# Preparation of attention by halves of a batch, with the second batch's preparation carried into the first unit of attention

**Profiler page.** How to read it: one execution, slowest core, us unless ns; L and a number is a source line. 1 busy time by engine, 2 the same in 40 slices (tenths; PEclk the granted TensorE clock), 3 DMA queues, 4 the chain that set the end, 5 groups by cost and what they waited for, 6 DMA issues and landing times.

```text
span 587.4 us, 10190 instructions
## 1 busy us (share of the span) xinstructions
PE 512.0 (87%) x2770; PEld 313.2 (53%) x2770; DVE 380.7 (65%) x1106; ACT 305.5 (52%) x755; POOL 251.1 (43%) x426
## 2 busy tenths in 40 slices
PE   2999689999999999999798699999976869999990
PEld 1555344545545445445345363453433758999990
DVE  7351578678778788788387658887832355555563
ACT  2723146737737647648435643575662445666650
POOL 7342046355354354454154114566520026777451
PEclk9975589999999999999699889999988779999996
DMA  5059926927928928437506520558322001253123
GB/s 169 18 136 287 322 43 145 166 51 169 155 55 191 138 62 193 93 67 171 131 1 156 122 56 1 124 131 327 99 65 71 1 15 37 65 146 122 34 70 119
DMA packets 55223, 66.47 MB, mean 113 GB/s; under 512 B 20896, under 2 KB 39328, under 8 KB 55040
## 3 DMA queue, kind: packets, MB, share of 16 engines
q1 hardware_dynamic: 52160, 60.55, 42.9%
q0 software_dynamic: 2496, 5.13, 2.6%
q10 hardware_dynamic: 512, 0.13, 0.1%
HBM read 23.04 MB, written 16.95 MB: 68 GB/s over the span
## 4 chain that ended last, share of the span: by engine, by line
PE 64%; DVE 15%; DMA 9%; issue 6%; ACT 3%; SPq 3%; POOL 0%; DVEq 0%; ACTq 0%; POOLq 0%
PE bank L1410 12%; PE bank L1445 11%; PE bank L1431 9%; PE bank L1650 5%; DMA stack<-mrow 4%; PE bank L1338 4%; DVE m L1014 4%; DVE bank L1019 3%; PE bank L1642 3%; PE bank L1342 2%; PE bank L1629 1%; DMA stack<-content 1%; ACT probs L789 1%; PE bank L1454 1%; PE bank L1631 1%
## 5 line engine op out<-in xcount | busy, mean ns | idle before, releaser
L789 ACT ACTIVATE probs<-bank 128x512 f32<-128x512 f32 (+3 forms) x384 | 171.5, 492 | 137.7 <-PE bank L1431 135.1
L1410 PE MATMUL bank<-stack 120*128 120x512 f32 (+2 forms) x384 | 152.7, 407 | 17.7 <-DVE m L1019 8.1
L1431 PE MATMUL bank<-stack 121*128 121x512 f32 (+2 forms) x384 | 152.2, 424 | 6.6 <-DMA stack<-mrow 3.6
L678 POOL TENSOR_SCALAR_AFFINE_SELECT probs<-probs 128x128 f32<-128x128 f32 x256 | 73.4, 299 | 141.7 <-ACT probs L789 139.1
L1410 PEld LDWEIGHTS bank<-stack 120*128 120x128 f32 x384 | 75.1, 196 | 101.3 <-DVE m L1019 40.6
L1014 DVE TENSOR_REDUCE m<-bank 128x1 f32<-128x512 f32 x128 | 88.1, 688 | 20.7 <-PE bank L1410 19.9
L1431 PEld LDWEIGHTS bank<-stack 121*128 121x128 f32 x384 | 71.8, 193 | 52.8 <-ACT probs L789 30.7
L1019 DVE CUSTOM_DVE_ANT_0 bank<-bank,mask 128x128 f32<-128x128 f32 (+3 forms) x128 | 62.5, 506 | 32.7 <-PE bank L1410 31.8
L1445 PE MATMUL bank<-probs,vals 128*9 128x512 f32 (+3 forms) x768 | 82.5, 508 | 0.1
L1019 DVE CUSTOM_DVE_ANT_0 bank<-bank,mask,m 128x128 f32<-128x128 f32 (+3 forms) x128 | 71.0, 555 | 16.6 <-PE bank L1410 8.5
L1259 DVE TENSOR_TENSOR hid<-bank,sg 128x352 f32<-128x352 f32 x46 | 24.1, 524 | 34.4 <-ACT sg L906 28.6
(11 more groups left out here) (170 smaller groups left out, 731.7 us busy)
## 6 DMA issues: line engine op xcount, KB each, us to landing
stack<-rot_kh SPq DMA_DIRECT2D x64, 128.0 KB, 2.4
stack<-rot_qh SPq DMA_DIRECT2D x64, 128.0 KB, 2.4
stack<-content SPq DMA_DIRECT2D x16, 384.0 KB
stack<-rot_kl SPq DMA_DIRECT2D x32, 128.0 KB, 2.4
content<-probs SPq DMA_DIRECT2D x8, 512.0 KB, 5.4
stack<-rot_ql SPq DMA_DIRECT2D x32, 128.0 KB, 2.4
gu_in<-gate_up SPq DMA_DIRECT2D x8, 352.0 KB, 5.9
content<-probs SPq DMA_DIRECT2D x8, 256.0 KB, 5.5
```

The costliest lines, as they stand in the source:

```text
L678: pool.affine_select(out=tri_p, in_=tri_p, compare_op=ALU.is_ge, fill=0.0, base=0, pattern=[[1, P]], channel_multiplier=-1).then_inc(maske ...
L789: act.activation(probs[c][:, j, p_off(c, kt):p_off(c, kt) + width], ST[(before(c, j) + kt) % len(ST)][:, at:at + width], ACT.Exp, scale=SC ...
L1410: pe.matmul(MX[n % len(MX)][:, 0:width], qs[p][0:QK, j, q0:q0 + P], ks[p][0:QK, j, k0:k0 + width], start=True, stop=True).then_inc(mx_done, 1)
L1431: pe.matmul(ST[n % len(ST)][:, 0:width], ks[p][0:QK + 1, j, P * kt:P * kt + P], qs[p][0:QK + 1, j, q0:q0 + width], start=True, stop=True). ...
```

**Old kernel.**

- time, median of 3 runs (us): 587.63 (585.24 to 589.8)
- profiled execution's own time (us): 589.2
- its span (us): 587.4
- TensorE busy: 512.0 us, 87%
- VectorE (DVE) busy: 380.7 us, 65%
- ScalarE (ACT) busy: 305.5 us, 52%
- GpSimd (POOL) busy: 251.1 us, 43%

**Reference program.**

```python
kv_c = x @ W_kv                                             # x is the layer norm of the input; rank 32
kv_c = kv_c * rsqrt(mean(kv_c * kv_c, -1) + EPS) * g_kv
q_c = x @ W_q                                               # rank 64
k_content, v, q_content = heads(kv_c @ W_kdec), heads(kv_c @ W_vdec), heads(q_c @ W_qdec)
k_rope, q_rope = rope(heads(x @ W_krope)), rope(heads(q_c @ W_qrope))
q, k = concat([q_content, q_rope], -1), concat([k_content, k_rope], -1)
scores = where(causal, einsum("bhqd,bhkd->bhqk", q, k) * scale, -inf)
out = einsum("bhqk,bhkd->bhqd", softmax(scores, -1), v).transpose(0, 2, 1, 3).reshape(B, T, H * DH) @ W_o
x = x + out
x = x + moe(layernorm(x))                                   # 8 experts, 2 chosen per token, inner width 352
```

**Modification.** The preparation no longer takes all four chunks through each stage. Chunk 0 (batch 0's first half) goes through all stages, then chunk 1. Of batch 1's chunks 2 and 3, transposes, key latents and mean squares are done among the first 13 maximum chunks, the rest in slots of unit 0 (`BESIDE`), one piece of a chunk in every second slot. Unit 0's stacks are filled from SBUF by halves: six rotary DMAs and six content DMAs a half, the latter issued by ScalarE; units 1 to 7 load content from DRAM as before, each of whose parts is now written once and is laid out by unit. The low half of the query latents is made by VectorE out of PSUM (the weight `W_q` stands twice in `w_qkv`, so that the product fills both halves of the partitions) where it was made by GpSimd and moved by DMA. Content of the queries is a product of split weights in two reduced matmuls. GpSimd normalises chunks 2 and 3. The row of ones of the stacks comes by DMA.

TensorE's new order of work before and in unit 0:

```diff
-            pe.wait_ge(vsd, NT)
-            pe.wait_ge(ks_ones, 1)
+            pe.wait_ge(consts, 7)
+            turn_tokens(0)
+            pe.wait_ge(ld_wqkv, 16)
+            latents(0)
+            keys(0)
+            pe.wait_ge(ld_wr, 32)
+            project(0, 0, ROPE_BANK[0])
+            project(0, 1, ROPE_BANK[1])
+            mean_squares(0)
...
+            project(0, 2, ROPE_BANK[2])
+            project(0, 3, ROPE_BANK[3])
+            root_rows(0)
...
+            content_q(0)
...
+            content_k(0)
+            turn_tokens(1)
+            latents(1)
+            pe.wait_ge(kvc_ok, 1)
+            keys(1)
+            project(0, 4, ROPE_BANK[4])
+            pe.wait_ge(qcl_ok, 2)
+            project(0, 5, ROPE_BANK[5])
+            pe.wait_ge(kvc_ok, 2)
+            mean_squares(1)
+            pe.wait_ge(wk_free, 3)
+            project(0, 6, ROPE_BANK[6])
             for n in range(LEAD):
                 m, k = chunk_of(n)
+                if n < 2:
+
+                    pe.wait_ge(wk_free, 5 + n)
                 max_chunk(0, m, k)
-
+                if n == 1:
+                    pe.wait_ge(wk_free, 4)
+                    project(0, 7, ROPE_BANK[7])
+                if n == 3:
+                    root_rows(1)
+                if n == 4:
+                    pe.wait_ge(conl[1], 1)
+                    content_q(1)
+                if n == 5:
+                    pe.wait_ge(conl[0], 1)
+                    content_k(1)
+                if n == 6:
+                    value_rows(0)
+                if n == 7:
+                    value_rows(1)
+                if n == 8:
+                    pe.wait_ge(conl[1], 2)
+                    turn_tokens(2)
+                if n == 10:
+                    pe.wait_ge(conl[0], 2)
+                    turn_tokens(3)
+                if n == 11:
+                    pe.wait_ge(wk_free, 8)
+                    keys(2)
+                if n == 12:
+                    keys(3)
...
+            pe.wait_ge(vsd, 2)
+            mean_squares(2)
```

The pieces of unit 0, and the first fill of the stacks:

```diff
+        BESIDE = [("qq", 2), ("qq", 3), ("rb", 2), ("rb", 3), ("con_q", 2), ("con_k", 2), ("con_q", 3), ("con_k", 3),
+                  ("val", 2), ("val", 3)]
...
+        BESIDE_LOW = {(1, 3): (1, 2), (2, 0): (0, 2), (2, 3): (1, 3), (3, 0): (0, 3)}
...
+        def beside(u, s, k, after):
+
+            at = SLOTS * s + k - 1 - after
+            if u == 0 and at >= 0 and at % 2 == 0 and at // 2 < len(BESIDE):
+                return BESIDE[at // 2]
+            return None, 0
...
+            def first_rotary(i):
+
+                a, c = HALVES[0][i]
+                for lo, k in ([(0, 0), (0, 2), (1, 1)], [(0, 0), (0, 1), (1, 2)])[a]:
+                    sp.wait_ge((h_ready, l_ready)[lo], i + 1)
+                    sp.dma_start((ks, qs)[a][0][R * k:R * k + R, :, CH * c:CH * c + CH].bitcast(F32),
+                                 rot[a][lo][:, CH * c:CH * c + CH].bitcast(F32)).then_inc(ld_rot0[c], 16)
...
+            def first_content(a, c, lo):
+
+                act.wait_ge((conh, conl)[lo][a], c + 1)
+                for k in ([(0, 2), (1,)], [(0, 1), (2,)])[a][lo]:
+                    act.dma_start((ks, qs)[a][0][3 * R + DH * k:3 * R + DH * k + DH, :, CH * c:CH * c + CH].bitcast(F32),
+                                  (con_h, con_l)[lo][a][c][0:DH * HG, :].bitcast(F32)).then_inc(ld_con0[c], 16)
...
-            def load_latents(i):
-
-                sp.wait_ge(qcl_ok, i + 1)
-                c = slice(CH * i, CH * i + CH)
-                sp.dma_start(qcT[RQ:2 * RQ, c].bitcast(F32), qcl[:, c]).then_inc(ld_qc[i // NC], 16)
...
+            def latents_low(i):
+                c = slice(CH * i, CH * i + CH)
+                dve.wait_ge(qch_ok, i + 1)
+                dve.tensor_tensor(out=qcT[RQ:2 * RQ, c], in0=QQ_BANK[i][RQ:2 * RQ, :],
+                                  in1=qcT[RQ:2 * RQ, c].bitcast(F32), op=ALU.subtract).then_inc(qcl_ok, 1)
```

In a query's first products, the waits change in this way:

```diff
+                if k == 0 and j == 0 and u == 0:
+                    pe.wait_ge(ld_con0[c], 96)
+                    pe.wait_ge(ld_rot0[c], 96)
+                if k == 0 and c == 0 and u > 0:
                     if j == 0:
-                        pe.wait_ge(ld_con[p], 32 * (u // 2 + 1))
-                    pe.wait_ge(ld_stk[p][j], 96 * (u // 2 + 1))
+                        pe.wait_ge(ld_con[p], 64 * ((u + 1) // 2))
+                    pe.wait_ge(ld_stk[p][j], 96 * ((u + 1) // 2))
```

More of the change, by code:

```diff
@@ L214, in block_kernel @@
         inside("yc_1", "probs1")
+        one = sb("one", [1, CH], F32R, at=home["oT"][0])
+        at = home["probs1"][0]
+        con_h = [[sb(f"con_h{a}{i}", [P, CH], F32R, at=at + 4 * CH * (20 + 2 * a + i)) for i in range(2)]
+                 for a in range(2)]
+        con_l = [[sb(f"con_l{a}{i}", [P, CH], F32R, at=at + 4 * CH * (13, 14, 15, 24)[2 * i + a]) for i in range(2)]
+                 for a in range(2)]
+        wqdh = sb("wqdh", [2 * RQ, P], F32R, at=at + 4 * CH * 10)
+        wqdl = sb("wqdl", [RQ, P], F32R, at=at + 4 * CH * 10 + 4 * P)
+        inside("con_l11", "probs1")
         attT, x2T = [r1[:, :], attT1[:, :]], [r1[:, :], x2T1[:, :]]
@@ L269, in block_kernel @@
         ld_wr = sem("ld_wr")
+        ld_rot0 = [sem(f"ld_rot0{c}") for c in range(NC)]
+        ld_con0 = [sem(f"ld_con0{c}") for c in range(NC)]
         wk_full = sem("wk_full")
@@ L346, in block_kernel @@
         at = NT * D
[L347 to L355, removed]
+        ones = flat[:, at:at + RKV]
@@ L356, in block_kernel @@
+        stats = flat[:, at + P:at + P + 6 * NT].rearrange("p (t c) -> p t c", c=6)
+        mv = flat[:, at + 2 * P:at + 2 * P + 2 * NT].rearrange("p (t c) -> p t c", c=2)
         flat = probs[1][:, :, :].rearrange("p j c -> p (j c)")
         xn = flat[:, 0:4 * CH].rearrange("p (t c) -> p t c", c=D)
+        conc = [flat[:, CH * a:CH * a + CH] for a in range(2)]
         kvc = flat[:, 4 * CH:8 * CH]
-        kvq = flat[:, 8 * CH:12 * CH]
+        kvq = flat[:, 8 * CH:10 * CH]
+        at = 10 * CH + 2 * P
@@ L368, in block_kernel @@
-        val_bank = [bank[4], bank[5], bank[0], bank[1]]
+        kv = slice(RQ, RQ + RKV)
+        T_BANK = [bank[i] for i in (0, 0, 3, 4)]
+        QQ_BANK = [bank[i] for i in (1, 1, 5, 5)]
+        KV_BANK = [bank[i] for i in (2, 2, 7, 3)]
+        MS_BANK = [bank[i] for i in (5, 2, 2)]
+        RB_BANK = [bank[i] for i in (5, 2, 5, 5)]
+        ROPE_BANK = [bank[i] for i in (3, 4, 6, 7, 0, 1, 6, 7)]
+        CON_BANK = [[bank[i] for i in (4, 4, 5, 5)], [bank[i] for i in (3, 3, 5, 5)]]
+        VAL_BANK = [bank[i] for i in (5, 2, 5, 5)]
@@ L449, in store_att @@
                              att[:, c, :, :]).then_inc(att_st[c], 16)
-            for j in range(HG):
-                load_rotary(0, j, 0)
+            first_rotary(0)
+            first_rotary(1)
             store_content(0)
[L454 to L457, removed]
+            first_rotary(2)
             sp.wait_ge(wk_full, 8)
             load_rot(1)
[L460 to L464, removed]
+            first_rotary(3)
+            store_content(1)
             def load_slots(b, i):
@@ L607, in low_weights, with later_norm, content_low @@
                                    op=ALU.subtract).then_inc(wql_ok, 1)
[L609 to L614, removed]
-            low_weights(0)
[L617 to L624, removed]
+            def later_norm(i):
+                pool.wait_ge(rrd, i + 1)
+                for t in range(4 * i, 4 * i + 4):
+                    pool.tensor_scalar(xn[:, t, :], xs[:, t, :], mv[:, t, 0:1], rstd[:, t:t + 1],
+                                       ALU.subtract, ALU.mult).then_inc(xn_late, 1)
+            def content_low(a, i):
+                pool.wait_ge(conc_ok[a], i - 1)
+                pool.tensor_tensor(out=con_l[a][i % 2][:, :], in0=conc[a],
+                                   in1=con_h[a][i % 2][:, :].bitcast(F32), op=ALU.subtract).then_inc(conl[a], 1)
+            low_weights(0)
+            pool.wait_ge(wqdh_ok, 1)
+            pool.tensor_tensor(out=wqdl[:, :], in0=wqd[0:RQ, :], in1=wqdh[0:RQ, :].bitcast(F32),
+                               op=ALU.subtract).then_inc(wqdl_ok, 1)
+            rotary_sum(0, 0)
+            rotary_low(0, 0)
+            rotary_sum(0, 2)
+            rotary_low(0, 2)
+            later_norm(2)
+            rotary_sum(0, 3)
+            rotary_low(0, 3)
+            later_norm(3)
             low_weights(1)
@@ L699, in _, with roots @@
         def _(act):
-            act.wait_ge(consts, 8)
-            for i in range(4):
+            act.dma_start(wqkv, w_qkv).then_inc(ld_wqkv, 16)
+            act.dma_start(wkr[:, :, :], w_kr[:, :, 0:P]).then_inc(ld_wr, 16)
+            act.dma_start(wqd, w_qdec).then_inc(ld_w, 16)
+            act.dma_start(wkd[kv, :], w_kdec).then_inc(ld_w, 16)
+            act.dma_start(wvd[kv, :], w_vdec).then_inc(ld_w, 16)
+            act.dma_start(gkv[kv, :], g_kv).then_inc(ld_w, 16)
+            act.wait_ge(consts, 2)
```

(174 more changed lines are left out.)

300 lines of the change are left out of this document (163 added, 137 removed).

**Predicted.** The prediction took the un-overlapped start before unit 0, and TensorE inside unit 0, as the limits. Earlier first maximum, longer lead and batch 1's products in unit 0 summed as 587.6 - 32 + 8 + 8 = 571.6 us; forecast 571, range 561 to 582.

**Effect.** New time over old: 1.0822, so slower.

The change made the kernel slower: 636.11 us median (632.65 to 636.81, 4 runs) against 587.46 us (585.24 to 589.8, 4 runs) on the same chip, a ratio of 1.0822 with a 95% interval of 1.0771 to 1.0872. The profiled execution spans 634.8 us where the one before spans 587.4 us.

What follows compares the result with a forecast made beforehand.

Steps and rivals of the forecast that it cites:

- Units 1 to 7 stay as they are: Units 1 to 7, after unit 0: predicted to stay as they are, as do the experts, with no term in the sum.
- Unit 0 pays 8 us for batch 1's remaining products: Unit 0: batch 1's latents, root rows, content and values add about 8 us of TensorE at full clock, all paid back.
- Unit 0 has no room: Inside unit 0: TensorE is the limit, busy 14.97 of 15 us at full clock, so added products are paid in full.
- The first maximum at about 31 us: Start, before unit 0: first product of maxima 22 to 25 us after the first normalisation, 32 us earlier than before.
- The lead takes 17 us: The 13 maximum chunks before the first score: 17 us instead of 9, 8 more, for the work moved in.
- The gain of the start: Start up to unit 0's first score: predicted at about 48 us, 24 us earlier than the 71.95 us before.
- The way to a slower end that was named: Lead and unit 0: in-order hand-overs stall TensorE at half clock, giving 595 us; slower by over 1% had chance 0.05.

**Why the prediction was wrong.**

The main cause: the change lays two sets of data out anew, and both new layouts slow their DMAs. (1) The rotary rows of a unit lie feature by feature, so each load of a head reads every fourth partition. Put alone into the kernel before, this made it 4.8% slower (ratio 1.0476, 1.039 to 1.0562): a 128 KB load landed in 3.8 to 4.3 us in place of 2.4. (2) The content is stored into DRAM with an outermost dimension of 4 and keeps only some 4 of 16 DMA engines busy (4.2 packets in flight, share 0.26). ScalarE waited 12.8 us for it in unit 0. With both undone in the changed kernel its ratio to the kernel before went from 1.0822 to 1.0158.

The path by which the slower rotary loads reach TensorE in units 1 to 7 of the changed kernel: it stood idle for 36.6 us in place of 22.5. A unit's first product waited for the rotary load itself (5.9 us in place of 0.8), and scores waited for the 2 KB rows of maxima, sent while these loads run (11.8 in place of 3.0). The other 5.4 us are busy time, at a mean clock of 0.94 in place of 0.97. With neighbouring partitions restored in these units alone the wait for the rotary load is gone, TensorE is idle for 24.5 us and its mean clock is 0.99. The share of the rows of maxima is not settled: with both layouts undone the scores still waited 10.5 us for them, and these units were nevertheless 15.9 us shorter.

All stretches below are of single profiled executions. Those of the experiments come from other chips, on which the kernel before is some 12 us (for the run with batch 1's products ahead of unit 0: 7 us) longer in all.

Step by step:

- "Units 1 to 7 stay as they are" was, together with unit 0's price, the step that failed. They took 339.8 us in place of 320.3 (+19.5). With neighbouring partitions restored in these units alone they took 317.0 us. The diff shows the stride in one line (`j:P:HG`). Bytes, rows and issues of these loads are the same, and neither the description of the change nor the prediction mentions it.
- "Unit 0 pays 8 us for batch 1's remaining products" was mis-sized, and left out the store of their results. Unit 0, from its first score to unit 1's, took 78.7 us in place of 41.9 (+36.8). 13.6 us of it went with the content stored in 128 rows. With both layouts undone it was 24.7 us longer, of which 15.9 us came back when these products were done ahead of the unit. TensorE was busy with them for 13.0 us and not 8: the 8 us were counted at full clock, and in that run the granted clock was 0.50 from 84 to 108 us. With the stride alone in the kernel before, unit 0 was 8.6 us longer too.
- "Unit 0 has no room", as TensorE is busy for 14.97 of 15 us at full clock, was read from a window that lies in unit 1 (115 to 130 us; unit 1 begins at 113.8). Unit 0 itself had TensorE busy for 37.1 of 42 us at a mean clock of 0.93. The conclusion, that the added products are paid in full, was too mild rather than too strict: they cost more than that.
- "The first maximum at about 31 us", 22 to 25 us after the first normalisation, came at 39.3 us, 32.7 us after it. Until 35.7 us TensorE worked through the products of both chunks that stand ahead of it, from 19 to 30 us at the clock 0.50; then it stood idle for 3.7 us, which the prediction gave no time: unit 0's stack was still being filled from SBUF, in 2048 B packets which took 0.27 us each with 17 in flight (22 to 31 us); its 256 KB loads landed in 6.3 to 12.0 us. In the runs with the content store made fast, TensorE waited 5.7 and 6.0 us for a load of that fill, and the first maximum came at 41.0 and 38.9 us, so the store wasn't what held it. A faster fill was not tried.
- "The lead takes 17 us" took 23.5 us: TensorE was busy for 23.3 of 23.7 us, at a mean granted clock of 0.57. The lead before took 8.9 us, so what was moved into it cost 14.5 us, not 8. The clock, 0.99 from 36 to 39.3 us, was at 0.50 again once TensorE went on after those 3.7 us of standing idle.
- The gain of the start was therefore 9.2 us, not 24. Its direction was right: the halves do bring the first score forward, by 8 to 12 us in all the changed kernels that keep batch 1's remaining products in unit 0.
- The way to a slower end that was named (a lead of 25 us and 24 us more in unit 0 with the lower clock lasting into it, 595 us) about describes what remains once the layouts are undone: a lead of 22.2 us, 24.7 us more in unit 0, and a ratio of 1.0158, that is 597 us on the first chip (587.5 x 1.0158). It was given too small a chance, and the DMA layouts were not among the ways at all.

What stays open: why the strided source is slower. The Trainium skill ("SBUF — State Buffer", section "Door 1: The DMA port swizzle") ties a DMA's rate to how many of 16 SBUF ports its partitions reach; 32 neighbouring partitions reach 8 of them, every fourth partition reaches all 16. By that page the strided reads should be no slower. The measurement differs, 168 GB/s against 193 in the bursts and 0.407 against 0.290 us for a packet of 4096 B, and it decides. Of unit 0, the last 9 us that remain with these products moved out are some 5 us of busy time at the lower mean clock (0.77 against 0.93) and 4 us of idle time; what the row of maxima, for which the scores wait 6.1 us there, queued behind is open.

**What to carry to other kernels.**

A transfer is not its bytes: before calling it unchanged, compare the outermost dimension and the partition step of both its sides, old and new, since here each alone cost 3 to 5% with the same bytes. Look for issues that are held long (2.4 us) while the DMA share is low (0.26): here that was a store on four engines. Loads "off the path" come onto it when they slow down: here the first product of a unit began to wait for its rotary load (5.9 us in place of 0.8), and scores waited longer for a row of 2 KB sent meanwhile. Take a row's "no room" from the stretch that the work is moved to. And work moved into a stretch that stalls must be costed at the clock granted there, not at full clock; interleaved it still came cheaper here (15.9 us) than as a block (27.7).

**What was not expected of the hardware.**

- A DMA from SBUF whose 32 source partitions stand 4 apart is slower than one from 32 neighbours, with the same destination and row size: 3.8 to 4.3 us against 2.4 us to landing for 128 KB in bursts.
- An outermost dimension of 4 on one side holds a 256 KB store from 128 partitions to 4.2 packets in flight, and SyncE's issue is then held 2.4 us; as 128 rows the same store has 17.0 in flight and moves 363 GB/s in place of 102.
- The SBUF to SBUF fill in packets of 2048 B took 0.27 us a packet with 17 in flight, where the store to DRAM took 0.093 us a packet with as many in flight.
